# Float16 graph attention in two layers: the drain turned by TensorE instead of by DMA, and another order of the prologue on ScalarE, VectorE and GpSimd

### What does this kernel compute?

```python
# x (64, 128, 384) f32, adj (64, 128, 128) f32, 12 heads of 32
h = relu(layernorm(x))
q, k, v = split_heads(h @ Wq + bq), split_heads(h @ Wk + bk), split_heads(h @ Wv + bv)
s = where(adj > 0, q @ k.T / sqrt(32) + beta * adj, -9e15)
x = x + merge(softmax(s) @ v)                      # layer 0

h = relu(layernorm(x))
q, k, v = split_heads(h @ Wq1.T), split_heads(h @ Wk1.T), split_heads(h @ Wv1.T + bv1)
s = q @ k.T * 384**-0.5 + 2 * adj                  # a row of all zeros gives zeros
x = x + merge(softmax(s) @ v) @ Wo.T + bo          # layer 1
```

### What does the change do?

In the drain (passes 120 to 127, `k >= DRAINED`) the normalised attention goes to `h_rows` in SBUF as float32, TensorE turns it into `ps_turn`, ScalarE and VectorE write the high and low part straight into `attnT`, and the DMA transpose of these passes is gone. In drain steps TensorE turns the attention of `t - 8` and does the output projection of `t - 9` ahead of the attention of `t - 7`; the output projection of pass 126 is done in step 134, ahead of the attention of pass 127. In the prologue ScalarE normalises rows 0 and 1 and writes the first high part before the first weight, and does the second weight after rows 2 and 3 were normalised and the third weight after all rows; VectorE does `rows_low(0)` before the first weight. GpSimd makes the scales of graphs 8 to 11 in step 2 ahead of the weight of that step, and ScalarE normalises row 8 before it writes the high parts of rows 6 and 7.

```diff
--- before.py
+++ after.py
@@ -35,6 +35,7 @@
 
 LOAD, STAT, ROOT, TURN, SPLIT = 11, 9, 6, 5, 4
 SCORE, EXP, LOW, ATTEND, LATE, OUT, STORE = 4, 5, 6, 7, 8, 9, 10
+DRAINED = PASSES - LATE
 ON_VECTOR, ROWED_O = GRAPHS + 8, PASSES - 12
 W_Q, W_K, W_V, W_O = range(4)
 FETCHED = [2, 0, 1, 5, 3, 4, 6]
@@ -170,6 +171,7 @@
         s_y = sem("s_y")
         s_sum = sem("s_sum")
         s_attn = sem("s_attn")
+        s_attn_turn = sem("s_attn_turn")
         s_attn_hi = sem("s_attn_hi")
         s_attn_lo = sem("s_attn_lo")
         s_attnT = [sem("s_attnT0"), sem("s_attnT1")]
@@ -198,8 +200,8 @@
 
         def attn_of(k):
 
-            if k + LATE >= PASSES:
-                return heads(ps_turn[:, 0:D])
+            if k >= DRAINED:
+                return heads(h_rows[:, k % 2, :])
             return heads(ps_o[:, 0:HEADS * VW])[:, :, 0:HD]
 
         def turned(k):
@@ -339,8 +341,6 @@
                     turn_attn(t - LATE)
                 if layer_of(t - LOW) is not None:
                     turn_probs(t - LOW, 1, s_lo_first, s_lo_last)
-                if layer_of(t - LATE) == 1 and layer_of(t) is None:
-                    turn_attn(t - LATE)
                 if layer_of(t - EXP) is not None:
                     turn_probs(t - EXP, 0, s_hi_first, s_hi_last)
 
@@ -473,6 +473,8 @@
                     return
                 if t == 0:
                     normaliser(BG)
+                if t == 2:
+                    normaliser(t + ROOT)
                 if t < RING:
                     weight_low(t + 3)
                 if layer_of(t) == 0:
@@ -484,7 +486,7 @@
                         shift(t - EXP)
                     if lows:
                         low_first(t - LOW)
-                    if roots:
+                    if roots and t != 2:
                         normaliser(t + ROOT)
                     if layer_of(t - LATE) == 0:
                         add_residual(t - LATE)
@@ -595,6 +597,12 @@
 
             def attn_high(k):
 
+                if k >= DRAINED:
+
+                    act.wait_ge(s_attn_turn, k + 1 - DRAINED)
+                    act.wait_ge(s_last, k - 1 - GRAPHS)
+                    nc.scalar.activation(attnT[:, k % 2, 0], tiles(ps_turn[:, 0:D]), ACT.Copy).then_inc(s_attn_hi, 1)
+                    return
                 act.wait_ge(s_attn, k + 1 - GRAPHS)
                 if layer_of(k - 2) == 1:
 
@@ -603,17 +611,17 @@
 
             act.wait_ge(s_consts, 4)
             nc.scalar.activation(one_exp[:, :], log_scale[:, :], ACT.Exp).then_inc(s_one_exp, 1)
-            weight_high(0)
             normal_rows(0)
             normal_rows(1)
             rows_high(0)
-            weight_high(1)
+            weight_high(0)
             rows_high(1)
             normal_rows(2)
             normal_rows(3)
+            weight_high(1)
             rows_high(2)
+            rows_high(3)
             weight_high(2)
-            rows_high(3)
 
             def step(t):
                 if t < 0:
@@ -631,10 +639,10 @@
                     if exps:
                         exp_last(t - EXP)
                     qk_high(t, 0)
+                    if t == 3:
+                        normal_rows(8)
                     for g in {2: (4, 5), 3: (6, 7)}.get(t, ()):
                         rows_high(g)
-                    if t == 3:
-                        normal_rows(8)
                     qk_high(t, 1)
                     for g in {1: (4, 5), 2: (6, 7)}.get(t, ()):
                         normal_rows(g)
@@ -798,6 +806,9 @@
                     if layer_of(k - 1) == 1:
 
                         dve.wait_ge(s_attn_lo, k - GRAPHS)
+                    if k >= DRAINED + 2:
+
+                        dve.wait_ge(s_attn_turn, k - 1 - DRAINED)
                     nc.vector.tensor_tensor(attn_of(k), sums, r, ALU.mult).then_inc(s_attn, 1)
                 else:
                     dve.wait_ge(s_recip, k + 1)
@@ -809,6 +820,10 @@
             def attn_low(k):
 
                 dve.wait_ge(s_attn_hi, k - GRAPHS + 1)
+                if k >= DRAINED:
+                    nc.vector.tensor_tensor(attnT[:, k % 2, 1], tiles(ps_turn[:, 0:D]), attnT[:, k % 2, 0],
+                                            ALU.subtract).then_inc(s_attn_lo, 1)
+                    return
                 nc.vector.tensor_tensor(heads(attn16[:, k % 2, 1, :]), attn_of(k), heads(attn16[:, k % 2, 0, :]),
                                         ALU.subtract).then_inc(s_attn_lo, 1)
 
@@ -831,6 +846,7 @@
                 statistics(k + 1)
                 aggregate(k)
                 aggregate(k + 1)
+            rows_low(0)
             weight_low(0)
 
             dve.wait_ge(s_v_row, 2 * DMA)
@@ -839,7 +855,6 @@
             low = slice(HD, HD + 1)
             nc.vector.scalar_tensor_tensor(bias_rows[low, 0, :], rows32[low, 0, :], WSCALE, bias_rows[low, 0, :],
                                            ALU.mult, ALU.subtract).then_inc(s_rows, 1)
-            rows_low(0)
             rows_low(1)
             weight_low(1)
             rows_low(2)
@@ -1043,7 +1058,7 @@
                 if layer_of(k - 1) == 0:
                     pe.wait_ge(s_y, k)
                 elif layer_of(k - 1) == 1:
-                    pe.wait_ge(s_attn if k - 1 + LATE >= PASSES else s_attn_lo, k - GRAPHS)
+                    pe.wait_ge(s_attn if k > DRAINED else s_attn_lo, k - GRAPHS)
                 for h in range(HEADS):
                     for m, (a, b) in enumerate(((0, 0), (0, 1), (1, 0))):
                         ins = nc.tensor.matmul(ps_o[:, VW * h:VW * (h + 1)], probsT[:, k % 2, a, h, :],
@@ -1061,9 +1076,20 @@
                     pe.wait_ge(s_hT_lo, k)
                 turn(h_rows[:, k % 2, :], turned(k)).then_inc(s_hT, 1)
 
+            def turn_attn(k):
+
+                pe.wait_ge(s_attn, k + 1 - GRAPHS)
+                if k > DRAINED:
+
+                    pe.wait_ge(s_attn_lo, k - GRAPHS)
+                turn(h_rows[:, k % 2, :], ps_turn).then_inc(s_attn_turn, 1)
+
             def project_out(k):
 
-                pe.wait_ge(s_attnT[k % 2], DMA * ((k - GRAPHS) // 2 + 1))
+                if k >= DRAINED:
+                    pe.wait_ge(s_attn_lo, k + 1 - GRAPHS)
+                else:
+                    pe.wait_ge(s_attnT[k % 2], DMA * ((k - GRAPHS) // 2 + 1))
                 if layer_of(k + OUT) is not None:
 
                     pe.wait_ge(s_qk_lo, 2 * (k + OUT) + 1)
@@ -1100,10 +1126,20 @@
                     project(t, 1)
                 if scored and layer_of(t) == 0:
                     score(t - SCORE)
-                if layer_of(t - ATTEND) is not None:
-                    attend(t - ATTEND)
-                if layer_of(t - OUT) == 1:
-                    project_out(t - OUT)
+                if layer_of(t) is not None:
+                    if layer_of(t - ATTEND) is not None:
+                        attend(t - ATTEND)
+                    if layer_of(t - OUT) == 1:
+                        project_out(t - OUT)
+                else:
+                    if layer_of(t - LATE) == 1:
+                        turn_attn(t - LATE)
+                    if layer_of(t - OUT) == 1 and t - OUT != PASSES - 2:
+                        project_out(t - OUT)
+                    if t - ATTEND == PASSES - 1:
+                        project_out(PASSES - 2)
+                    if layer_of(t - ATTEND) is not None:
+                        attend(t - ATTEND)
                 for k in {0: (), 1: (), 2: (), 3: (8,)}.get(t, (t + TURN,)):
                     if layer_of(k) is not None:
                         turn_rows(k)
```

### Where does the old version spend its time?

One profiled execution on the slowest core, in us unless ns is written; L12 is line 12 of the kernel. 1 busy time (PEld: TensorE's weight loads), 2 busy tenths in 40 slices (PEclk: granted clock), 3 DMA queues, 4 the chain that ended last, 5 costly groups with the idle time before them and its releaser, 6 DMA issues.

```text
span 995.7 us, 38551 instructions
## 1 busy us (share of the span) xinstructions
PE 940.6 (94%) x13708; PEld 620.5 (62%) x13708; DVE 855.9 (86%) x4438; ACT 865.2 (87%) x1865; POOL 877.5 (88%) x900
## 2 busy tenths in 40 slices
PE   4899999999999999998989999999999999999855
PEld 2566666666666666665656666666666666666532
DVE  5589999999989999989888999889998989988852
ACT  4699999999999999989788888888888888887770
POOL 3679999999999999999899999999999999997780
PEclk9999999999999999999999999999999999999978
DMA  9158999999999999998999999999999999899795
GB/s 299 51 113 176 190 191 200 195 190 196 189 186 184 185 207 186 187 188 158 186 166 184 189 179 185 201 187 175 188 185 191 187 186 182 171 167 162 143 194 114
DMA packets 510598, 179.01 MB, mean 180 GB/s; under 512 B 458308, under 2 KB 510408, under 8 KB 510408
## 3 DMA queue, kind: packets, MB, share of 16 engines
q1 hardware_dynamic: 510408, 176.56, 92.6%
HBM read 38.09 MB, written 25.17 MB: 64 GB/s over the span
## 4 chain that ended last, share of the span: by engine, by line
PE 67%; POOL 12%; DMA 7%; SPq 4%; DVE 4%; issue 3%; ACT 3%; DVEq 0%; POOLq 0%; ACTq 0%
PE ps_qk L969 26%; PE ps_v L969 23%; PE ps_o L1049 8%; DMA probsT<-probs 6%; PE ps_s L1031 5%; POOL probs L430 3%; POOL probs L424 3%; PE ps_turn L960 3%; POOL scores L411 3%; SPq L289 2%; DVE scores L751 2%; POOL rstd L400 1%; POOL y L436 1%; SPq L300 1%; ACT scores L572 1%
## 5 line engine op out<-in xcount | busy, mean ns | idle before, releaser
L751 DVE CUSTOM_DVE_ANT_0 scores<-ps_s,bias 128x128 f32<-128x128 f32 x1536 | 340.4, 284 | 0.1
L969 PE MATMUL ps_qk<-hT,w 128*128 128x512 f16 x1152 | 269.5, 379 | 0.5 <-DVE qk L726 0.5
L572 ACT ACTIVATE scores<-scores,log_top 128x128 f32<-128x128 f32 x768 | 237.4, 392 | 5.5 <-POOL log_top L418 4.5
L430 POOL TENSOR_TENSOR probs<-scores,probs 128x768 f16<-128x768 f32 x128 | 210.6, 1645 | 10.2 <-ACT probs L587 5.2
L424 POOL TENSOR_TENSOR probs<-scores,probs 128x768 f16<-128x768 f32 x128 | 211.4, 1652 | 5.1
L969 PE MATMUL ps_v<-w,hT 128*128 128x384 f16 x1152 | 212.9, 331 | 0.7 <-issue 0.7
L411 POOL TENSOR_TENSOR scores<-scores,top 128x768 f32<-128x768 f32 x128 | 188.2, 1470 | 10.9 <-DVE top L751 10.3
L969 PEld LDWEIGHTS ps_qk<-hT,w 128*128 128x128 f16 x1152 | 112.8, 98 | 123.4 <-DVE qk L726 0.8
L1049 PE MATMUL ps_o<-vals,probsT 128*128 128x33 f16 x4608 | 137.0, 178 | 25.6 <-DMA probsT<-probs 19.6
L969 PEld LDWEIGHTS ps_v<-w,hT 128*128 128x128 f16 x1152 | 114.3, 99 | 68.2 <-issue 5.8
L1049 PEld LDWEIGHTS ps_o<-vals,probsT 128*128 128x128 f16 x4608 | 129.3, 96 | 37.2 <-DMA probsT<-probs 25.5
(11 more groups left out here) (82 smaller groups left out, 1357.8 us busy)
## 6 DMA issues: line engine op xcount, KB each, us to landing
xin<-in_x_dram SPq DMA_DIRECT2D x64, 192.0 KB, 3.2
x<-y SPq DMA_DIRECT2D x64, 192.0 KB, 3.6
xin<-x SPq DMA_DIRECT2D x64, 192.0 KB, 3.1
out_dram<-y SPq DMA_DIRECT2D x64, 192.0 KB, 3.7
adj_in<-in_adj_dram SPq DMA_DIRECT2D x32, 256.0 KB, 3.6
probsT<-probs SPq DMA_TRANSPOSE x256
scores<-in_L_gnn_Wv_dram SPq DMA_DIRECT2D x2, 576.0 KB, 6.5
scores<-in_L_gnn_Wq_dram SPq DMA_DIRECT2D x2, 576.0 KB, 6.4
```

Source lines behind the costliest of these rows:

```text
L430: nc.gpsimd.tensor_tensor(probs[:, k % 2, 1, SHIFTED:HEADS], scores[:, k % RING, SHIFTED:HEADS], probs[:, k % 2, 0, SHIFTED:HEADS], ALU.su ...
L572: ins = nc.scalar.activation(t, t, ACT.Exp, bias=log_top[:, k % RING, j:j + 1])
L751: ins = nc.vector.tensor_tensor_reduce(scores[:, k % RING, h, :], ps_s[:, j, P * u:P * (u + 1)], bias[:, k // BG % 2, k % BG, :], SCALES[l ...
L969: ins = nc.tensor.matmul(dst, stationary(a, t), moving(b, t), start=(row is None and t == 0 and n == 0), stop=(t == KT - 1 and n == 2))
```

### What were the times without the change?

| | |
|---|---|
| median of 3 runs | 997.9 us (997.04 to 1000.77) |
| the profiled execution | 997.38 us, span 995.7 us |
| TensorE busy | 940.6 us (94%) |
| VectorE busy | 855.9 us (86%) |
| ScalarE busy | 865.2 us (87%) |
| GpSimd busy | 877.5 us (88%) |
| TensorE in 0 to 20, 20 to 40, 40 to 60 us | 7.71, 15.96, 19.10 us busy |
| TensorE in 940 to 960, 960 to 970, 970 to 980, 980 to 996 us | 11.21, 5.94, 5.15, 8.67 us busy |
| mean granted clock in those four | 0.83, 0.80, 0.84, 0.80 |

### What did the forecast say?

The prediction took the middle to be bound by TensorE, so that gains at either end stay: 997.9 - 6 (prologue) - 4 (drain) = about 988 us. It predicted 988.5 us, between 984.5 and 993.5.

### Did it help?

Change in run time: -1.3%.

The changed kernel takes 984.73 us (median of four runs, 979.73 to 988.04) against 999.34 us before (median of four); the ratio is 0.9865, with a 95% interval from 0.9842 to 0.9888. That is 11 to 16 us less. The profiled execution took 979.73 us, the shortest of the four, with a span of 978.0 us, 17.7 us under the span before.

What follows compares the result with a forecast made beforehand.

Steps and rivals of the forecast that it cites:

- The prologue, about 6 forecast: Start of the kernel: rows normalised before the weight and scales made earlier, together about 6 us less.
- the rows fit into ScalarE's wait for the weight: Prologue: two normalisations (1.3 us) fit before the weight lands, so the first q and k product starts near 15.1 us: minus 2.6.
- TensorE's 4.05 us of idle time before the turn of row 8: Prologue: the wait is for graph 8's scales behind a GpSimd weight; made in step 2 they come 5 us earlier: minus 3.5.
- the TensorE-bound middle keeps the gain: Between the two ends: TensorE is almost never idle, nothing is touched, so what either end gives should stay.
- The drain, minus 4 to 5 forecast: End of the kernel: without the attention's DMA transposes and with a new TensorE order, together 4 to 5 us less.
- first drain step, 120 to 121: Start of the drain: the first drain step loses 2 us.
- 121 to 126, and to 127 with one more projection: Drain steps: minus 5 over six steps, plus 3 for one more projection ahead of the last attention.
- start of 127 to the end: Behind the last attention: no 3.3 us reciprocal wait, and 3.0 us of DMA become about 1.2 of turn: minus 5.
- The tail: Behind the last attention: the reciprocal no longer waits for the other projection and a turn replaces the DMA: minus 5.
- TensorE's own loop: Drain: attention, normalisation, turn and projection, with waits about 5.8 us a step, against attentions every 6.6 us before.
- The way to slower: Both ends: low clock makes the drain lose 4, later weight waits eat the prologue's early start: 1000 us; slower 0.02.

### Why was the prediction right, and which of its steps was off?

The prediction was 988.5 us, with 984.5 to 993.5; measured were 984.73, inside by 0.2 us, and that it fell inside is luck, as the four runs go from 979.73 to 988.04. The gain was forecast at 9.4 us and came out at 13.5 (ratio 0.9865). The main cause is that idle time of TensorE at the two ends went, and none in the middle was added: TensorE works 939.1 us instead of 940.6 in a span of 978.0 instead of 995.7, so it is idle for 38.9 us instead of 55.1. With the prologue part alone the kernel took 988.06 us against 997.04 (ratio 0.9908), with the drain part alone 991.18 (ratio 0.9942), so both ends have a share in it.

**The prologue, about 6 forecast, 7.0 measured: right in its mechanism, one term somewhat too small.** The prediction said that the rows fit into ScalarE's wait for the weight, minus 2.6; the first q and k product started 2.27 us earlier. It said that TensorE's 4.05 us of idle time before the turn of row 8 came from scales made behind a weight, minus 3.5. With only that part undone TensorE stood idle for 4.05 us again, and the first reciprocal came 5.6 us later (69.57 instead of 63.99), 0.64 of them because that execution's first product happened to start later. So this term is near 5 us, and the price of 3.5 was too low for a reason that stood in the trace: behind the idle time the next nine matmuls ran at the lower clock, 2.95 us instead of 1.62. Single executions scatter here by a microsecond: the first reciprocal comes at 70.98, 72.33 and 72.17 us in three profiles of kernels with the old prologue and at 63.59 to 64.08 in four with the new one, so the part is worth 7 to 9 us.

**That the TensorE-bound middle keeps the gain: right.** With the prologue part alone, 6.9 us at pass 0 were 6.45 us at pass 120. The changed kernel's profiled execution shows 2.3 us more there, 9.3 us at pass 120, in code that the change doesn't touch. The kernel before with only its last stores moved to another queue gained 2.1 us in the same passes, and over the eight profiles of this case the passes from 0 to 120 take 865.6 to 868.4 us, so such 2 us are the scatter of single executions and no effect of the change. At the layer boundary (460 to 520 us) the granted clock fell twice in the profile before, and once in each of these two: over 500 to 520 us it was 0.91 before and 1.00 after the change. That the falls make up the 2 us fits, but isn't shown.

**The drain, minus 4 to 5 forecast, minus 8.4 measured: the step that was off is the size of this term.** From the reciprocal of pass 120 to the end the profiles have 56.8 us before and 48.4 after. By parts, counted from the start of one attention to the next:

| | forecast | before | after | difference |
|---|---|---|---|---|
| first drain step, 120 to 121 | +2 | 5.9 | 9.1 | +3.2 |
| 121 to 126, and to 127 with one more projection | -5 + 3 | 34.0 + 5.6 | 26.3 + 7.0 | -7.7 + 1.4 |
| start of 127 to the end | -5 | 15.8 | 10.5 | -5.3 |

The tail was priced well: the reciprocal no longer waits 3.3 us for a projection, and 3.0 us of DMA became a turn of 0.55 us with its waits. The loss in the first step is taken back in the next, as the attention of pass 122 had waited 5.3 us for its probabilities before: from 120 to 122 it is 14.6 us before and 13.8 after. The steps behind it were priced wrong. The prediction took TensorE's own loop, 5.8 us, as the pace of the new drain; at full clock it is 4.4 us, as the changed kernel's timeline of TensorE shows:

```profile
956.07 1.06 PE L1064 MATMUL ps_o<-vals,probsT 128*128 128x33 f16 x36
958.47 0.55 PE L975 MATMUL ps_turn<-ident,h_rows 128*128 128x128 f32 x3 [1.34 <-DVE h_rows L812]
...
960.48 1.06 PE L1064 MATMUL ps_o<-vals,probsT 128*128 128x33 f16 x36
```

Attention and normalisation take 2.4 us of it, the turn and the projection 2.0. Of the five steps from 121 to 126 two went at that pace or near it (4.6 and 4.4 us). One met the low clock (5.8 us). The other two (5.9 and 5.6) waited 1.2 and 1.0 us for transposed probabilities, and there the chain of waits ran on GpSimd, which makes the probabilities and took 5.0 us for a pass. In the profile of the drain part alone it ran on GpSimd from 940 to 966 us. So TensorE's loop was not what set the pace up to 946 us. The prediction had no term for GpSimd, whose 5.0 us are likely the next limit of this drain; no run tests it. The low clock, which the prediction put half into every step, came less often: over the four stretches of 10 us from 930 to 970 us the granted clock was 0.83, 1.00, 0.83 and 1.00, and before, from 940 to 980 us, 0.78, 0.88, 0.80 and 0.84. The spacing is also the least steady part: the same drain took 52.9, 53.9 and 56.0 us from the attention of pass 120 to the end in three profiles of kernels that have it, and 61.3, 62.7 and 63.0 in three with the attention still turned by DMA (in the last of them the stores went from another queue). So the drain gives 8.4 us in this pair of profiles and 5.3 in the profile of the drain part alone, while by the timed runs of that part it is 4 to 8 us; closer than that it isn't settled.

**Why the old drain was slow.** The prediction named the DMA queue, which would have a fifth less to move, but gave the pace to TensorE's loop. The chain of waits of the kernel before ran along SyncE's queue from 950 to 974 us. With eight unused transposes put back into the changed kernel at the old place, which nothing on the compute engines waits for, the chain was on the queue again and the drain took 59.0 us, against 52.9 to 56.0 without them; by the ratios the kernel lost 4.7 us. With the old drain's stores taken off that queue the kernel took 998.66 us, ratio 1.0014: the queue's transposes only took longer to issue (two in 3.97 us), at a DMA share of 1.09. So it was the DMA engines behind the queue that were full from 950 us on, and less to transpose is what helped. Whether the engines are held up by the transposition itself or by its small packets wasn't told apart.

**The order in TensorE's program is a second cause.** With TensorE's old order in the drain and everything else changed the kernel took 986.83 us, 3.8 us more by the ratios with intervals that overlap a little, its drain 58.4 us instead of 52.9, and 3.3 us of the difference lay behind the start of the last attention, where VectorE's reciprocal waited for the sum behind a projection. The prediction counted 3.3 us for this wait. How much the order is worth is less sure, as part of that wait was the lower clock (the projection's nine matmuls took 3.09 us there, against 1.62 at full clock).

**The way to slower** (low clock through all of the drain, later weights eating the early start) did not come in the changed kernel: the weights were in time, and the clock came back up. The low clock can last through a drain, though: with the prologue part alone, and the old drain, the profiled execution had a granted clock of 0.67 from 940 to 980 us. What that would cost the new drain was not measured.

### What carries over to other kernels?

When a kernel is bound by one engine in the middle, look at its idle time at the two ends by cause, and price with it the lower clock that follows a long wait. In a drain, ask which resource each step's chain runs along before and after the change: a queue whose issue times grow may only show full DMA engines, and moving items to another queue then gives nothing, where fewer bytes to transpose do. Ask also which engine sets the pace once that resource is relieved: here it was GpSimd for a while, which the forecast had left out. And put the work that a waiting engine's in-order program needs first ahead of the work that only ends later.

### What did the runs show of the hardware that I had not expected?

In the drain before, the DMA engines were full at 179 to 200 GB/s from 950 to 980 us (share 1.07 to 1.08), mostly with transposes, while the first 20 us, plain loads, moved 281 GB/s at a share of 0.91. Near the end, where one transfer comes after the other, a transpose of the attention moved 215 GB/s from 988.10 to 988.80 us at a share of 1.12, and the store behind it 310 GB/s from 989.30 to 989.80 us at 0.87. The Trainium skill says in "Advanced Engine Details and Errata", under X-Bar Transpose, that transposing DMAs are as fast as regular ones on this chip; these rows disagree for the transposes of this kernel (128 rows of 16-bit values, packets under 512 bytes, where most packets of the loads and stores are larger), and the measurement decides.

TensorE turned three 128x128 float32 tiles in 0.49 to 0.55 us at full clock, where the DMA of the old drain needed a median of 3.1 us from issue to landing for the six 16-bit tiles of the same attention. The Trainium skill's "VectorE: DVE Perf Modes", in its section on the three transpose paths, likewise puts TensorE's transpose ahead of the DMA's; the order agrees here.
